# Norms in halves, experts chosen from the logits, and a plainly ruled order of two streams

## The diff under test

Nine of the sub-layers get a norm that works on two halves of 256 columns, each half in a bank of its own, in the centring product, the square, the mean product and the logarithm; the last exponential and the product with the centred values stay whole. The gate takes the first expert as the place where logit minus maximum is zero; the softmax's sum, reciprocal and product move behind the choice, and are gone in `L2Ffn`, whose two weights come from the second expert's exponential alone. One GpSimd operation adds a negated constant in place of a subtraction. The constant products are 715 in place of 938, twelve of them of 512 columns and the others of 128. All strings of `RUNS` are new: they repeat from turn to turn, and on TensorE they switch between the streams 1500 times in place of 1106. At the end of `L2Ffn` in the second turn, the old order on TensorE has A's last piece 16 pieces before B's last, and A's next layer among those; the new order has B's last products, 12 constant products, A's last piece, B's last piece. The products of A's expert groups start behind B's `rank` product in both.

```diff
+class HalfNorm(Norm):
+    PE, DVE, ACT = ("centre0", "centre", "var0", "var"), ("h",), ("sq0", "sq", "ln0", "ln", "rstd")
+    HALVES = ((0, slice(0, G // 2), "0"), (1, slice(G // 2, G), ""))
+
+    def centred(self, s):
+        return self.k.banks[s][:, G // 2:3 * G // 2]
+
+    def variance(self, s):
+        return self.k.banks[s][:, 5 * G // 2:7 * G // 2]
+
+    def pe(self, eng):
+        self.pe_centre(eng)
+        yield
+        yield from self.pe_var(eng)
+        yield
+
+    def pe_centre(self, eng):
+        k, u, s = self.k, self.sub, self.sub.s
+        u.input_ready(eng)
+        for _, cols, name in self.HALVES:
+            eng.matmul(self.centred(s)[:, cols], k.const("centre"), k.b(self.src, s)[:, cols], start=True, stop=True)\
+               .then_inc(u.pe.sem, u.pe.one("centre" + name))
+
+    def pe_var(self, eng):
+        k, u, s = self.k, self.sub, self.sub.s
+        for half, cols, name in self.HALVES:
+            if half:
+                yield
+            eng.wait_ge(u.act.sem, u.act.at("sq" + name))
+            eng.matmul(self.variance(s)[:, cols], k.const("mean"), k.b(self.rstd, s)[:, cols], start=True, stop=True)\
+               .then_inc(u.pe.sem, u.pe.one("var" + name))
+
+    def act(self, eng):
+        yield from self.act_squares(eng)
+        yield
+        yield from self.act_rstd(eng)
+        yield
+
+    def act_squares(self, eng):
+        k, u, s = self.k, self.sub, self.sub.s
+        for half, cols, name in self.HALVES:
+            if half:
+                yield
+            eng.wait_ge(u.pe.sem, u.pe.at("centre" + name))
+            eng.activation(k.b(self.rstd, s)[:, cols], self.centred(s)[:, cols], ACT.Square)\
+               .then_inc(u.act.sem, u.act.one("sq" + name))
+
+    def act_rstd(self, eng):
+        k, u, s = self.k, self.sub, self.sub.s
+        for _, cols, name in self.HALVES:
+            eng.wait_ge(u.pe.sem, u.pe.at("var" + name))
+            eng.activation(k.b(self.rstd, s)[:, cols], self.variance(s)[:, cols], ACT.Ln, **self.ln)\
+               .then_inc(u.act.sem, u.act.one("ln" + name))
+            yield
+        eng.wait_ge(u.act.sem, u.act.at("ln"))
+        eng.activation(k.b(self.rstd, s), k.b(self.rstd, s), ACT.Exp, scale=-0.5)\
+           .then_inc(u.act.sem, u.act.one("rstd"))
...
-class TwiceNorm(Norm):
+class TwiceNorm(HalfNorm):
...
     PE, ACT = ("logit",), ("gexp",)
-    DVE = ("glogit", "gmax", "gsub", "gsum", "grecip", "gprob", "gm0", "ge0", "gkey0", "gmk0", "gsel0", "grest",
-           "gm1", "ge1", "gkey1", "gmk1", "gsel1", "gboth", "gate")
+    DVE = ("gmax", "gsub", "gkey0", "gmk0", "gsel0", "grest", "gm1", "ge1", "gkey1", "gmk1", "gsel1", "gboth")
+    PROBS = ("gsum", "grecip", "gprob")
...
-        eng.activation(self.g(0), self.g(0), ACT.Exp).then_inc(u.act.sem, u.act.one("gexp"))
+        eng.activation(self.g(1), self.g(0), ACT.Exp).then_inc(u.act.sem, u.act.one("gexp"))
...
     def dve_logits(self, eng):
         k, u, s = self.k, self.sub, self.sub.s
+        logits = k.psum[s][3][:, 0:32].rearrange("p (t e) -> p t e", e=8)
         eng.wait_ge(u.pe.sem, u.pe.at("logit"))
         if self.bias:
-            ins = eng.tensor_tensor(self.t8(0), k.psum[s][3][:, 0:32].rearrange("p (t e) -> p t e", e=8),
-                                    k.weight(self.bias).unsqueeze(1).broadcast_to([128, NT, 8]), ALU.add)
-        else:
-            ins = eng.tensor_copy(self.g(0), k.psum[s][3][:, 0:32])
-        ins.then_inc(u.dve.sem, u.dve.one("glogit"))
-        yield
-        eng.wait_ge(u.dve.sem, u.dve.at("glogit"))
-        eng.tensor_reduce(self.sm(0), self.t8(0), AX.X, ALU.max).then_inc(u.dve.sem, u.dve.one("gmax"))
+            eng.tensor_tensor(self.t8(0), logits, k.weight(self.bias).unsqueeze(1).broadcast_to([128, NT, 8]), ALU.add)\
+               .then_inc(u.dve.sem, u.dve.one("glogit"))
+            yield
+            eng.wait_ge(u.dve.sem, u.dve.at("glogit"))
+            logits = self.t8(0)
+        eng.tensor_reduce(self.sm(0), logits, AX.X, ALU.max).then_inc(u.dve.sem, u.dve.one("gmax"))
         yield
         eng.wait_ge(u.dve.sem, u.dve.at("gmax"))
-        eng.tensor_tensor(self.t8(0), self.t8(0), self.over(0), ALU.subtract).then_inc(u.dve.sem, u.dve.one("gsub"))
+        eng.tensor_tensor(self.t8(0), logits, self.over(0), ALU.subtract).then_inc(u.dve.sem, u.dve.one("gsub"))
+
+    def dve_choice(self, eng):
+        u, g, t8 = self.sub, self.g, self.t8
+        rev = self.k.const("rev").unsqueeze(1).broadcast_to([128, NT, 8])
+        yield from self.dve_logits(eng)
+        yield
+        eng.wait_ge(u.dve.sem, u.dve.at("gsub"))
+        eng.scalar_tensor_tensor(t8(2), t8(0), 0.0, rev, ALU.is_equal, ALU.mult).then_inc(u.dve.sem, u.dve.one("gkey0"))
+        yield
+        eng.wait_ge(u.dve.sem, u.dve.at("gkey0"))
+        eng.tensor_reduce(self.sm(5), t8(2), AX.X, ALU.max).then_inc(u.dve.sem, u.dve.one("gmk0"))
+        yield
+        eng.wait_ge(u.dve.sem, u.dve.at("gmk0"))
+        eng.tensor_tensor(t8(3), t8(2), self.over(5), ALU.is_equal).then_inc(u.dve.sem, u.dve.one("gsel0"))
+        yield
+        eng.wait_ge(u.act.sem, u.act.at("gexp"))
+        eng.wait_ge(u.dve.sem, u.dve.at("gsel0"))
+        eng.scalar_tensor_tensor(g(4), g(3), -2.0, g(1), ALU.mult, ALU.add).then_inc(u.dve.sem, u.dve.one("grest"))
+        yield
+        eng.wait_ge(u.dve.sem, u.dve.at("grest"))
+        eng.tensor_reduce(self.sm(4), t8(4), AX.X, ALU.max).then_inc(u.dve.sem, u.dve.one("gm1"))
+        yield
+        eng.wait_ge(u.dve.sem, u.dve.at("gm1"))
+        eng.tensor_tensor(t8(5), t8(4), self.over(4), ALU.is_equal).then_inc(u.dve.sem, u.dve.one("ge1"))
+        yield
+        eng.wait_ge(u.dve.sem, u.dve.at("ge1"))
+        eng.tensor_tensor(t8(5), t8(5), rev, ALU.mult).then_inc(u.dve.sem, u.dve.one("gkey1"))
+        yield
+        eng.wait_ge(u.dve.sem, u.dve.at("gkey1"))
+        eng.tensor_reduce(self.sm(6), t8(5), AX.X, ALU.max).then_inc(u.dve.sem, u.dve.one("gmk1"))
+        yield
+        eng.wait_ge(u.dve.sem, u.dve.at("gmk1"))
+        eng.tensor_tensor(t8(6), t8(5), self.over(6), ALU.is_equal).then_inc(u.dve.sem, u.dve.one("gsel1"))
+        yield
+        eng.wait_ge(u.dve.sem, u.dve.at("gsel1"))
+        eng.tensor_tensor(g(7), g(3), g(6), ALU.add).then_inc(u.dve.sem, u.dve.one("gboth"))
...
     def dve_probs(self, eng):
         u = self.sub
-        eng.wait_ge(u.act.sem, u.act.at("gexp"))
-        eng.tensor_reduce(self.sm(1), self.t8(0), AX.X, ALU.add).then_inc(u.dve.sem, u.dve.one("gsum"))
...
-        eng.tensor_scalar(k.b("t3", s), k.b("t5", s), k.const("row0"), k.const("row1"), ALU.mult, ALU.subtract)\
+        eng.tensor_scalar(k.b("t3", s), k.b("t5", s), k.const("row0"), k.const("minus_row1"), ALU.mult, ALU.add)\
...
     def dve_weights(self, eng):
-        k, u, s, sm = self.k, self, self.s, self.gate.sm
-        best = k.small[s][:, 28:36].rearrange("p (o t) -> p o t", t=NT)
-        eng.tensor_tensor(k.small[s][:, 44:48], sm(3), sm(4), ALU.add).then_inc(u.dve.sem, u.dve.one("wsum"))
+        k, u, s, second = self.k, self, self.s, self.gate.sm(4)
+        eng.tensor_scalar(k.small[s][:, 44:48], second, 1.0, None, ALU.add).then_inc(u.dve.sem, u.dve.one("wsum"))
         yield
         eng.wait_ge(u.dve.sem, u.dve.at("wsum"))
-        eng.reciprocal(k.small[s][:, 48:52], k.small[s][:, 44:48]).then_inc(u.dve.sem, u.dve.one("wrecip"))
+        eng.reciprocal(k.small[s][:, 52:56], k.small[s][:, 44:48]).then_inc(u.dve.sem, u.dve.one("wrecip"))
         yield
         eng.wait_ge(u.dve.sem, u.dve.at("wrecip"))
-        eng.tensor_tensor(self.shares(), best, k.small[s][:, 48:52].unsqueeze(1).broadcast_to([128, 2, NT]), ALU.mult)\
+        eng.tensor_tensor(k.small[s][:, 56:60], k.small[s][:, 52:56], second, ALU.mult)\
            .then_inc(u.dve.sem, u.dve.one("weights"))
         yield
...
-    pe="212311414122424131111122122412133141211222221111111111111111221111212212111223251121214111327112121611151311"
-        "315122421324132232111124114241131312144131611134111221121111111481111211241214213221212242521321121113111211"
...
+    pe="212311312121212142412111112211112211122111111111111111122122111111111111111122111122111211121134231121213111"
+        "112231322214121121141411211161113111132411221222113312212241121412131151416111242213231111111481111211341313"
+        "212111212112212121522311131311131111111111141ag4111111111111111111111111111111111111121ca2212111311111112132"
+        "121111121122111111121311131212111111324231212213212712112121614112221211111111221111221112211111111111111112"
+        "212211111111111111112211112211121112113423112121311111223132221412112114141121116111311113241122122211331221"
+        "2241121412131151416111242213231111111481111211341313212111212112212121522311131311131111111111141ag411111111"
...
         number, s = at.get(sum(done), (0, 0))
         for _ in range(number):
-            bank = k.psum[s][int(spare[s][done[s]])]
```

(67 more changed lines are left out.)

129 lines of the change are left out of this document (60 added, 69 removed).

## The computation

```python
def _layernorm(x, axis=-1, eps=1e-05):
    m = jnp.mean(x, axis=axis, keepdims=True)
    v = jnp.var(x, axis=axis, keepdims=True)
    return (x - m) / jnp.sqrt(v + eps)

# a feed-forward part with experts, in words of code
h = _layernorm(x)
p = softmax(h @ Wr)            # 8 experts
w, idx = top_k(p, 2)           # equal values: the lower index
x = x + sum of w * expert[idx](h)
```

## Where the time went without the edit

| | before |
|---|---|
| time, median of 3 runs | 2816.53 us (2789.32 to 2821.97) |
| the profiled execution's own time | 2808.64 us |
| its span | 2806.8 us |
| PE busy (TensorE products) | 2480.7 us, 88% |
| DVE (VectorE) busy | 1559.5 us, 56% |
| ACT (ScalarE) busy | 1222.0 us, 44% |
| POOL (GpSimd) busy | 461.5 us, 16% |

### Profiler output for the unedited kernel

The page is one execution under the profiler, slowest core; times in us unless marked ns, Lnnn a source line. Parts: engine busy times, 40 slices in busy tenths (PEclk is TensorE's granted clock), DMA queues, the critical chain, the costliest instruction groups (busy, mean ns, idle before and its releaser), DMA issues.

```text
span 2806.8 us, 57509 instructions
## 1 busy us (share of the span) xinstructions
PE 2480.7 (88%) x23862; PEld 1651.5 (59%) x23862; DVE 1559.5 (56%) x3302; ACT 1222.0 (44%) x2086; POOL 461.5 (16%) x319
## 2 busy tenths in 40 slices
PE   4999799789999979977899988997899998898688
PEld 2574456676658445666565734567655663566657
DVE  3336857446543686733664377572465449665265
ACT  3345155363343525544434542554543452454442
POOL 0002511211000161121100034012200006202120
PEclk9998899998998889988999988998999999999998
DMA  6000000552000000056200000007510000003610
GB/s 238 2 2 1 1 9 8 178 161 78 18 2 1 1 1 9 8 145 188 83 18 1 1 1 5 6 10 219 163 41 11 2 1 1 1 3 95 198 50 9
DMA packets 79300, 137.90 MB, mean 49 GB/s; under 512 B 18112, under 2 KB 65344, under 8 KB 78144
## 3 DMA queue, kind: packets, MB, share of 16 engines
q1 hardware_dynamic: 74512, 121.56, 13.9%
q0 software_dynamic: 4384, 10.36, 1.2%
q10 hardware_dynamic: 144, 2.29, 0.2%
HBM read 118.05 MB, written 16.12 MB: 48 GB/s over the span
## 4 chain that ended last, share of the span: by engine, by line
PE 58%; DVE 15%; SPq 7%; issue 7%; ACT 6%; DMA 3%; POOL 2%; DVEq 0%; ACTq 0%
SPq L2783 4%; PE psum L232 3%; SPq L2784 3%; PE psum L238 3%; DVE tmp L2384 3%; PE psum L2505 3%; PE psum L534 2%; PE psum L3224 2%; PE psum L556 2%; PE psum L517 2%; PE psum L904 2%; DMA moe_weights<-expert_d 2%; PE psum L1494 2%; PE psum L567 2%; PE psum L1449 2%
## 5 line engine op out<-in xcount | busy, mean ns | idle before, releaser
L3224 PEld LDWEIGHTS psum<-consts 128*128 128x128 f32 x1876 | 254.8, 204 | 107.5 <-issue 105.6
L3224 PE MATMUL psum<-consts 128*128 128x128 f32 x1876 | 285.9, 295 | 0.0
L2505 PE MATMUL psum<-tmp,moe_weights 128*128 128x128 f32 x1440 | 191.0, 286 | 43.4 <-DMA moe_weights<-expert_d 40.7
L2505 PEld LDWEIGHTS psum<-tmp,moe_weights 128*128 128x128 f32 x1440 | 177.9, 200 | 55.0 <-issue 37.0
L2412 POOL TENSOR_TENSOR tmp<-tmp 128x1024 f32<-128x1024 f32 x64 | 182.3, 2857 | 140.2 <-DVE tmp L2384 140.2
L2384 DVE TENSOR_TENSOR_SCAN tmp<-tmp 128x1024 f32<-128x1024 f32 x64 | 174.5, 2732 | 0.8
L261 ACT ACTIVATE tmp<-psum 128x512 f32<-128x512 f32 x104 | 62.1, 597 | 219.1 <-PE psum L232 219.0
L203 ACT ACT_TABLE_LOAD x105 | 134.7, 1283 | 20.3 <-PEq L3277 18.5
L2537 PE MATMUL psum<-moe_weights,tmp 128*128 128x128 f32 x720 | 99.8, 291 | 43.8 <-DMA moe_weights<-expert_d 42.0
L1555 ACT COPY tmp<-psum 128x512 f32<-128x512 f32 x128 | 74.8, 586 | 110.6 <-PE psum L1481 110.1
L2537 PEld LDWEIGHTS psum<-moe_weights,tmp 128*128 128x128 f32 x720 | 91.4, 203 | 53.2 <-issue 48.2
(11 more groups left out here) (410 smaller groups left out, 5357.1 us busy)
## 6 DMA issues: line engine op xcount, KB each, us to landing
moe_weights<-expert_d SPq DMA_DIRECT2D x360, 192.0 KB, 2.7
moe_weights<-moe_d SPq DMA_DIRECT2D x4, 4120.0 KB, 12.7
results<-tmp SPq DMA_DIRECT2D x24, 256.0 KB, 3.1
tmp<-sorted SPq DMA_DIRECT2D x8, 512.0 KB, 4.5
tmp<-sorted SPq DMA_DIRECT2D x8, 448.0 KB, 5.6
weights<-weights_d SPq DMA_DIRECT2D x1, 2243.0 KB, 25.3
weights<-weights_d ACTq DMA_DIRECT2D x1, 2232.0 KB, 15.8
consts<-consts_d SPq DMA_DIRECT2D x1, 2102.5 KB, 15.7
```

Of the source, the lines that this page charges most:

```text
L2505: mm = eng.matmul(k.banks[s][:, at:at + 128], self.part(name, q, j, c), self.turned(self.EACH * q + j), start=True, stop=True)
L3224: eng.matmul(bank[:, 0:128], k.const("centre"), k.const("ident"), start=True, stop=True)
```

## Expected

It took the streams as bound partly by TensorE's own work, partly by chains across engines. Of 60 us shortened, half is hidden: minus 30, against plus 30 for the order, near nothing: 2800 us, range 2720 to 2885.

## Measured

Change in run time: +1.7%.

The changed kernel takes 2846.18 us (median of four, 2836.14 to 2856.12), the kernel before 2819.25 us in the same comparison: a ratio of 1.0169 with a 95% interval of 1.0121 to 1.0218. The ratio sets the undisturbed executions of both kernels against each other, so it is not the quotient of these two medians; in the later comparisons the kernel before took 2796 to 2800 us in the median. The change makes the kernel slower, by 1.7%; whether by more than 2% the interval leaves open. The prediction had it a little faster. The time lies inside the range that was given; the direction was wrong.

What follows compares the result with a forecast made beforehand.

Steps and rivals of the forecast that it cites:

- The order's price: At the end of the expert layer the new order leaves the gathers uncovered: some 8 us a turn, 30 over four.
- the way back of the expert layer: Eight gathers of 0.95 us, two scalings and a sum, no longer covered by the other stream: some 8 us a turn.
- The strongest way to the slower side: Regular order makes engines wait for a late stream: 20 us more a turn, 2890 us; over 2% slower had chance 0.27.
- The shorter chains: Halved norms, choice from the logits and the GpSimd operation shorten chains across engines: some 60 us for each stream.
- each norm in halves: In 72 norms the second half's product runs beside the first half's square: 1 us each, 36 us for each stream.
- each choice of experts: At 24 gates, some six DVE operations and the exponential's wait leave the chain: 1.7 us each, 20 us for each stream.
- the GpSimd operation: The operation of 3.05 us, done eight times, may fall nearer to others on that engine: some 5 us for each stream.
- Half of it reaches the end: Of the 60 us gained in a stream's chains the other stream hides about half: minus 30 us.
- The constant products: On TensorE, 715 constant products in place of 938 cost nothing where the engine was idle.

## Looking back

### Why the prediction was wrong

The main cause: the new order of the pieces costs more than the shorter arithmetic gives back. With the old arithmetic in the new order the kernel took 2905.17 us, 1.0369 of the kernel before; the changed kernel stands at 1.0169; and with the new arithmetic in the old order it took 1.0017. The prediction weighed some 30 us of gain against some 30 us of loss. In the new order the runs showed 57 us against 104. Both sizes were off, and they offset each other in part; that the time still fell into the range that was given is luck.

**The order's price: the step that failed.** The prediction put it at 8 us a turn, 30 us in all, and looked for it at one place: the way back of the expert layer, where the gather of the results is no longer covered by the other stream's work. That wait is there. At this place TensorE ran none of the layers' own products for 27.2 us in the four turns, against 9.4 before, some 18 us more. But the order as a whole cost 104 us with the old arithmetic, together with constant products that were placed for the new one. With the new arithmetic it cost 43 us when each order had its own constant products (1.0169 against 1.0017, good to some 17 us), and 57 us without any, so the loss belongs to the order of the pieces itself. With the new arithmetic a turn grew from 679.9 to 697.9 us from the old order to the new, 14.4 us of it in layer 1 and layer 2's attentions and 0.3 in the expert layer; with the old arithmetic layer 0 took the most, 16.7 of 29.6 us. The prediction did not look for it there.

The strongest way to the slower side that the prediction named, engines waiting for a stream that is late elsewhere, was put at 20 us more a turn. That makes 80 us, with the 30 some 110 us for the order alone (the 2890 us that it gave are 10 more than its 2800 and these 80). With the old arithmetic 104 us were measured, near in size. That late streams are the reason is not shown: B ends 21.6 us behind A where it was 45.5.

**The shorter chains.** The prediction gave each norm in halves 1 us and each choice of experts 1.7 us, together with the GpSimd operation some 60 us for each stream. For the choice this was right and rather low: from the first maximum to the mask of both experts the median fell from 5.15 to 3.03 us. For the norms it was about twice too high: from the start of the centring product to the end of the exponential the 72 norms took 4.80 us in the median before and 4.27 after, although the shortest fell from 4.22 to 3.37.

**Half of it reaches the end.** This step took no account of the order. With the new arithmetic put into the old order the kernel took 1.0017 of the time before (0.9979 to 1.0054), that is no gain; within the new order the same arithmetic brought 57 us, good to some 26. On each engine the pieces of both streams run in one fixed order. In the old one, with the new arithmetic, a choice took 5.50 us in the median and not 3.03: VectorE's own work for it fell by 0.92 us in the mean, but the other pieces between its steps stayed at 1.74 us and the idle time grew by 0.71.

**The constant products.** The prediction let fewer of them cost nothing where TensorE was idle. What the lower number costs was not measured by itself. That constant products matter is: without any of them the time went from 1.0169 to 1.0660 of the kernel before, some 137 us. With further ones in gaps of over 0.6 us of its own trace, 1052 for 715, the changed kernel took 2823.34 us at a granted clock of 0.950 for 0.931; by the ratios that is 17 us less, within the noise. The Trainium skill, "TensorE: Matmul & The Clock Gate", section "HAM oscillation — how this bites in real kernels", puts the penalty of a throttled stretch at its length times one minus the ratio of the clocks. By that rule the 85 us more at half clock, between the old and the new order at the same arithmetic (clocks of 0.945 and 0.931), would be 42 us, an estimate. The traces show 37 us of it: the layers' own products ran 302 us at half clock for 228, and half of the difference is what a full clock would have saved. The two executions are 49.5 us apart, so the rule agrees with them as a bound on that part. Whether the clock is here a cause of the longer time or follows from the order's gaps is not separated by this.

**What stays open.** Why the new order costs what it does is not shown. With the gaps of each order filled by the same rule, both orders ran at 0.95 of the full clock and were still 27 us apart by their ratios, 31 us in the two traces. Of these 31 us, 13 are idle time of TensorE (295.0 and 308.0 us) and 26 are in the layers' own products (2217.0 us in the old order, 2242.6 in the new one; the lower clock explains 12 of the 26); the time with constant products alone is 8 us less. Of 85 lines of own products that both have, 46 take longer, the most by 7.4 us. The number of switches between the streams on TensorE does not order the runs: with 1172 and 1446 switches the two hybrids named next took longer than the changed kernel with its 1500. Two hybrids of the orders, one with the old order from the expert layer to the next layer 0 and one with it in layer 1 and layer 2's self attention, took 2875.69 and 2878.37 us: what grew, at the joints between the orders above all, outweighed what either part gave, so no single stretch of the order can be named as the place of the loss.

### What to carry to other kernels

Where engines run a fixed merge of two streams, a shorter chain is worth what the merge lets through: the same change of arithmetic was worth nothing in one order and some 57 us in another, so a change of lengths and a change of order have to be costed, and tried, apart and together. Products that keep TensorE's clock up belong to the gaps of one order; read those from that order's own trace, since products that fit another order's gaps cost 118 us here, and further ones in its own gaps cost nothing. A wait that can be named is not the whole price of an order: here it was some 18 us. When two orders are compared, look at how far one stream runs ahead and at the granted clock of each stage before looking for a single exposed wait.

### What the runs showed of the hardware that was not expected

TensorE's clock fell to half while it was busy nearly all the time. In the changed kernel the granted clock fell to 1.2 GHz at 1621.9 us, in the third turn, and stayed there for 20.5 us. The windows ahead of it, in it and behind it (window and length, then busy us and count of PE, of PE's weight loads, of DVE, ACT and POOL, then mean granted clock, DMA share and GB/s):

```profile
1601.50:1621.50 20.00, 19.61 (x145) 16.55 (x145) 4.82 (x12) 13.93 (x36) 0.00 (x0) 1.00 0.01 1
1621.50:1642.00 20.50, 20.50 (x37) 7.98 (x37) 8.31 (x13) 7.51 (x11) 0.00 (x0) 0.51 0.00 0
1642.00:1662.00 20.00, 19.31 (x79) 8.68 (x77) 14.47 (x19) 12.80 (x15) 5.31 (x3) 0.99 0.00 1
```

TensorE was busy for 19.61 of the 20 us ahead of the fall, at full clock. In the turns before and after it the clock fell at the same place, at 925.6 and 2321.6 us, again for 20.5 us:

```profile
905.50:925.50 20.00, 19.61 (x146) 16.55 (x144) 4.82 (x12) 14.08 (x37) 0.00 (x0) 1.00 0.00 1
925.50:946.00 20.50, 20.50 (x36) 7.99 (x35) 8.30 (x13) 7.36 (x10) 0.00 (x0) 0.50 0.00 0
2301.50:2321.50 20.00, 19.61 (x145) 16.55 (x145) 4.82 (x12) 13.58 (x36) 0.00 (x0) 1.00 0.00 1
2321.50:2342.00 20.50, 20.50 (x39) 8.55 (x39) 7.84 (x12) 7.46 (x11) 0.00 (x0) 0.50 0.00 0
```

The timeline of TensorE around the fall in the third turn (start, duration, line, tiles, shape, idle time before it):

```profile
1615.02 2.01 PE L980 MATMUL psum<-tmp,moe_weights 128*128 128x80 f32 x16
1617.43 1.07 PE L1024 MATMUL psum<-consts,tmp 128*80 128x128 f32 x8 [0.40 <-DVE tmp L1091]
1618.43 1.12 PE L2279 MATMUL psum<-tmp,weights 32*128 32x512 f32 x2
1619.48 1.04 PE L2281 MATMUL psum<-tmp,weights 32*32 32x512 f32 x2
1620.45 2.38 PE L1030 MATMUL psum<-tmp 80*128 80x64 f32 x16
1622.62 1.17 PE L3264 MATMUL psum<-consts 128*128 128x128 f32 x4
1623.72 2.08 PE L2245 MATMUL psum<-tmp,weights 32*128 32x512 f32 x4
```

Small products stand ahead of the fall, among them some on 32 of the 128 rows (L2279, L2281). Whether it is they that let the clock fall was not tried; idle time, 0.4 us of these 20, does not explain it.

GpSimd took 3.05 us for one `tensor_scalar` of 128x512 with a product and a subtraction before, and 1.25 us with a product and the addition of a negated constant after. With the subtraction in the new order of the pieces it took 2.57 us, with the addition in the old order 1.73 us, so both the form and the order around it count.
